# Vision tower with sequence attention and top-2 experts: a reordered prologue, and row attention with its steps in another order and on other engines

## What was changed

In the prologue, block 0 of group 0 is loaded alone and the other blocks are asked for when it has landed; block 0 of group 1 is asked for ahead of the late weights. The convolution of the first block takes all `x_hi*w_hi` matmuls first, then `w_lo`, then `x_lo`, each behind its own wait. Block 2 of group 0 and block 0 of group 1 are split on GpSimd instead of VectorE. In row attention, TensorE takes mix, products and turn in that order, with the turn four tiles ahead instead of three; ScalarE takes the exponential of a tile ahead of the move. The multiplication by the reciprocal goes from VectorE to GpSimd. `h_rows` and `n_rows` get 16 more columns for the logits: ScalarE writes the row's own logits, scaled by its deviation, into `h_rows`, and the one addition of the mix also adds the logits, which replaces the separate move and the separate additions of the logits.

```diff
+HW = CW + E
...
-            for j in range(NB):
-                load(0, j)
+            load(0, 0)
+            sp.wait_ge(raw_in[0], RAW)
+            load(0, 1)
+            load(0, 2)
             weight(gwkv, "ga_wkv", class_in)
             row("ga_ln_kv_g", class_in)
             weight(router, "w_router", class_in)
+            load(1, 0)
             weight(wq, "la_wq", late_in)
...
-            for g in (1, 2):
-                for j in range(NB):
-                    load(g, j)
+            for g, j in ((1, 1), (1, 2), (2, 0), (2, 1), (2, 2)):
+                load(g, j)
...
-            pool.wait_ge(lo_made, NB + 2)
+            split_lo(0, 2, begun=0)
+            split_lo(1, 0, begun=2)
             split_lo(1, 2)
...
+            pool.memset(n_rows[:, :, C:CW], 0.0).then_inc(pad_zero, 1)
...
+            def weight_rows(t):
+                pool.wait_ge(inverted, t + 1)
+                pool.tensor_scalar(s_slots[0:R, t % 4, :], s_slots[0:R, t % 4, :], soft2[0:R, t % 4, 2:3], None, ALU.mult)\
+                    .then_inc(weighted, 1)
...
+            for t in (0, 2, 4):
+                normal(t)
+            for t in range(LATE):
+                if t % 2 == 0 and t + 6 < LATE:
+                    normal(t + 6)
+                if t == LATE - 1:
+                    for late in (LATE, LATE + 2):
+                        normal(late)
+                weight_rows(t)
...
+            split_hi(0, 0)
             act.dma_start(col_vectors[:, :, :], a["cols"]).then_inc(fold_in, 16)
             act.dma_start(wkv[:, :, :], mpn(a["la_wkv"])).then_inc(fold_in, 16)
             act.dma_start(rows["la_ln_kv_g"][:, :],
                           a["la_ln_kv_g"].rearrange("(o c) -> o c", o=1).broadcast_to([P, C])).then_inc(fold_in, 16)
-            for j in range(NB):
-                split_hi(0, j)
+            split_hi(0, 1)
+            split_hi(0, 2)
...
-            def route_move(t):
-                act.wait_ge(added, t + 1)
-                act.activation(logit[0:R, t, :], ps[0:R, 4 + t % 2, C:C + E], ACT.Copy).then_inc(mix_routed, 1)
-            def attention(lot, between, end):
-                lo, hi = LOTS[lot][0], LOTS[lot][-1] + 1
-                if lot == 0:
-                    act.wait_ge(p2v, LOT_KNOWN[0])
-                    for t in (1, 3):
-                        normal(t)
-                    for t in range(3):
-                        rows_move(t)
-                for i in range(lo, end):
-                    if lot == 0 and i % 2 == 0 and i + 5 < hi:
-                        normal(i + 5)
-                    if i + 3 < hi:
-                        rows_move(i + 3)
-                    if lo + 4 <= i:
-                        route_move(i - 4)
...
-                    if i < hi:
-                        act.wait_ge(max_found, i + 1)
-                        act.activation(n_rows[0:R, i, C:C + E], ps[0:R, 2 + i % 2, R:R + E], ACT.Copy)\
-                            .then_inc(nw_moved, 1)
-                        act.activation(s_slots[0:R, i % 4, :], s_slots[0:R, i % 4, :], ACT.Exp, scale=-1.0,
-                                       bias=soft2[0:R, i % 4, 0:1], accum_out=soft2[0:R, i % 4, 1:2]).then_inc(exped, 1)
-                    between(i)
...
+            def weigh(t):
+                act.wait_ge(max_found, t + 1)
+                act.activation(h_rows[0:R, t, CW:HW], ps[0:R, 2 + t % 2, R:R + E], ACT.Copy, scale=row_std[0:R, t:t + 1])
+                act.activation(n_rows[0:R, t, CW:HW], ps[0:R, 2 + t % 2, R:R + E], ACT.Copy).then_inc(nw_moved, 1)
+                act.activation(s_slots[0:R, t % 4, :], s_slots[0:R, t % 4, :], ACT.Exp, scale=-1.0,
+                               bias=soft2[0:R, t % 4, 0:1], accum_out=soft2[0:R, t % 4, 1:2]).then_inc(exped, 1)
...
+            act.wait_ge(p2v, LOT_KNOWN[0] + 1)
+            normal(1)
+            rows_move(0)
+            normal(3)
+            rows_move(1)
+            rows_move(2)
+            normal(5)
+            rows_move(3)
+            for i in range(LATE):
+                weigh(i)
+                if i + 4 < LATE:
+                    rows_move(i + 4)
+                if i % 2 == 1 and i + 6 < LATE:
+                    normal(i + 6)
+                beside_early(i)
+            act.wait_ge(p2v, LOT_KNOWN[1] + 1)
+            normal(LATE + 1)
+            for t in LOTS[1]:
+                rows_move(t)
+            for t in LOTS[1]:
+                weigh(t)
...
-            pe.wait_ge(w_split, W_SPLIT)
+            def conv_first():
+                c, w = BLKS[0]
+                def mm(m, wt, xt, k, start=False, stop=False):
+                    return pe.matmul(ps[:, m, 0:w], wt[:, k, P * m:P * m + P], xt[:, k, c:c + w], start=start, stop=stop)
+                pe.wait_ge(w_split, 1)
+                pe.wait_ge(hi_made, 1)
+                for m in range(2):
+                    for k in range(KFULL):
+                        mm(m, w_hi, x_hi, k, start=(k == 0))
+                pe.wait_ge(w_split, W_SPLIT - 2)
+                for m in range(2):
+                    for k in range(KFULL):
+                        mm(m, w_lo, x_hi, k)
+                pe.wait_ge(w_split, W_SPLIT)
+                pe.wait_ge(lo_made, 1)
+                for m in range(2):
+                    for k in range(KFULL):
+                        mm(m, w_hi, x_lo, k)
+                    mm(m, w_hi, x_hi, KFULL)
+                    mm(m, w_hi, x_hi, KFULL + 1, stop=True).then_inc(conv_done, 1)
+            conv_first()
...
             def mix(t):
                 pe.wait_ge(weighted, t + 1)
+                if t == 0:
+                    pe.wait_ge(pad_zero, 2)
                 if t >= 2:
                     pe.wait_ge(added, t - 1)
-                    pe.wait_ge(mix_routed, t - 1)
                 pe.wait_ge(nw_moved, t + 1)
-                pe.matmul(ps[0:R, 4 + t % 2, 0:C + E], s_slots[0:R, t % 4, :], n_rows[0:R, t, :],
+                pe.matmul(ps[0:R, 4 + t % 2, 0:HW], s_slots[0:R, t % 4, :], n_rows[0:R, t, :],
                           start=True, stop=True).then_inc(mixed, 1)
-            def attention(lot, close, end):
-                lo, hi = LOTS[lot][0], LOTS[lot][-1] + 1
-                if lot == 0:
-                    for t in range(3):
-                        turn_rows(t)
-                    for t in range(2):
-                        products(t)
-                for i in range(lo, end):
-                    if i + 3 < hi:
-                        turn_rows(i + 3)
-                    if i + 2 < hi:
-                        products(i + 2)
-                    if lo <= i - 2 < hi:
-                        mix(i - 2)
-                    close(i)
...
+            for t in range(3):
+                turn_rows(t)
+            products(0)
+            turn_rows(3)
+            products(1)
+            for i in range(LATE):
+                if i >= 2:
+                    mix(i - 2)
+                if i + 2 < LATE:
+                    products(i + 2)
+                if i + 4 < LATE:
+                    turn_rows(i + 4)
+                early_close(i)
+            turn_rows(LATE)
+            turn_rows(LATE + 1)
+            mix(LATE - 2)
+            products(LATE)
+            turn_rows(LATE + 2)
+            mix(LATE - 1)
+            products(LATE + 1)
+            products(LATE + 2)
+            for t in LOTS[1]:
+                mix(t)
...
+            dve.tensor_tensor(w_lo[:, :, :], w_conv[:, 0:KFULL, :], w_hi[:, 0:KFULL, :].bitcast(F32), ALU.subtract)\
+                .then_inc(w_split, 1)
 
             dve.tensor_tensor(w_hi[:, KFULL + 1, :], w_conv[:, KFULL + 1, :], w_hi[:, KFULL + 1, :].bitcast(F32),
                               ALU.subtract).then_inc(w_split, 1)
-            dve.tensor_tensor(w_lo[:, :, :], w_conv[:, 0:KFULL, :], w_hi[:, 0:KFULL, :].bitcast(F32), ALU.subtract)\
-                .then_inc(w_split, 1)
-            dve.wait_ge(w_split, 3)
+            dve.wait_ge(w_split, 4)
...
-            split_lo(1, 0)
...
-            split_lo(0, 2)
...
+            def find_max(t):
+                dve.wait_ge(sums_done, t + 1)
+                if t >= 4:
+                    dve.wait_ge(mixed, t - 3)
+                dve.tensor_tensor_reduce(out=s_slots[0:R, t % 4, :], in0=ps[0:R, 2 + t % 2, 0:R],
+                                         in1=neg_mask[0:R, :], scale=-1.0, scalar=3e38, op0=ALU.add, op1=ALU.min,
+                                         accum_out=soft2[0:R, t % 4, 0:1]).then_inc(max_found, 1)
+            def invert(t):
+                dve.wait_ge(exped, t + 1)
+                dve.reciprocal(soft2[0:R, t % 4, 2:3], soft2[0:R, t % 4, 1:2]).then_inc(inverted, 1)
+            def add(t):
+                dve.wait_ge(nw_moved, t + 1)
+                dve.wait_ge(mixed, t + 1)
+                dve.tensor_tensor(h_rows[0:R, t, :], h_rows[0:R, t, :], ps[0:R, 4 + t % 2, 0:HW], ALU.add).then_inc(added, 1)
+                dve.wait_ge(added, t + 1)
+                row_stats(t)
...
```

(80 more changed lines are left out.)

43 lines of the change are left out of this document (12 added, 31 removed).

## The program it belongs to

```python
h = tok_ref(x, ...)                 # 128 images: 14x14 patch conv to 144 tokens of 256; windows of 9;
                                    # local attention in each window, 16 windows; a class row by global attention
h = concat([cls_tok, h], axis=1)    # 18 rows of 256 for each image
n = layernorm(h)
scores = einsum('bid,bjd->bij', n, n)
h = h + einsum('bij,bjd->bid', softmax(scores, axis=1), n)
n = layernorm(h)
g = softmax(n @ w_router)           # 16 experts, top 2 of each row, capacity 2 rows an expert and image
h = h + collect(expert_ffn(dispatch(n, g)))
```

## Where the time went without the edit

| | us |
|---|---|
| median of 3 runs (lowest to highest) | 753.88 (753.37 to 756.11) |
| the profiled execution, its span | 754.39, 752.9 |
| busy in the span: TensorE matmul, VectorE, ScalarE, GpSimd | 673.3, 499.9, 377.6, 282.1 |
| TensorE busy in 0 to 20, in 40 to 60, in 60 to 80 | 1.25, 13.45, 16.28 |
| granted TensorE clock in 600 to 620, in 645 to 665 | 0.68, 0.50 |

### Its profile

The page is one execution under the profiler, slowest core; times in us unless marked ns, Lnnn a source line. Parts: engine busy times, 40 slices in busy tenths (PEclk is TensorE's granted clock), DMA queues, the critical chain, the costliest instruction groups (busy, mean ns, idle before and its releaser), DMA issues.

```text
span 752.9 us, 15840 instructions
## 1 busy us (share of the span) xinstructions
PE 673.3 (89%) x5229; PEld 620.8 (82%) x5229; DVE 499.9 (66%) x1620; ACT 377.6 (50%) x785; POOL 282.1 (37%) x197
## 2 busy tenths in 40 slices
PE   0968999999999999999999999999996686179998
PEld 0967899999999999999999999999985554078877
DVE  3776676868677686866868676685784557861156
ACT  1343555555656555555555556555343433673343
POOL 2012544653556455365644536564001301340000
PEclk9999999999999999999999999999999779579999
DMA  9973072442616334271533517150040108300012
GB/s 246 239 176 114 1 201 75 127 127 69 188 26 176 83 112 133 62 192 36 162 99 96 138 57 195 52 145 9 1 118 13 32 0 240 96 1 1 0 44 84
DMA packets 56649, 74.67 MB, mean 99 GB/s; under 512 B 5203, under 2 KB 54055, under 8 KB 56615
## 3 DMA queue, kind: packets, MB, share of 16 engines
q1 hardware_dynamic: 55239, 72.80, 35.2%
q10 hardware_dynamic: 1376, 1.42, 0.7%
HBM read 69.34 MB, written 4.85 MB: 99 GB/s over the span
## 4 chain that ended last, share of the span: by engine, by line
PE 80%; DVE 7%; SPq 5%; ACT 3%; DMA 2%; issue 2%; POOL 0%; DVEq 0%
PE ps L792 29%; PE ps L949 9%; PE ps L979 9%; PE ps L941 5%; PE ps L1204 4%; SPq L338 3%; PE ps L831 3%; PE ps L855 2%; PE ps L1247 2%; PE ps L818 2%; PE ps L844 2%; PE ps L1216 2%; PE ps L1122 2%; PE ps L866 2%; PE ps L1132 2%
## 5 line engine op out<-in xcount | busy, mean ns | idle before, releaser
L464 POOL TENSOR_TENSOR x_lo<-x_raw,x_hi 128x1512 fp32r<-128x1512 f32 (+1 forms) x43 | 149.8, 3483 | 267.3 <-DVE patch L1465 107.3
L792 PE MATMUL ps<-x_hi,w_hi 128*128 128x378 f32 (+1 forms) x576 | 182.1, 360 | 22.5 <-DVE x_hi L1310 18.8
L792 PE MATMUL ps<-x_lo,w_hi 128*128 128x378 f32 (+1 forms) x384 | 132.8, 346 | 0.0
L792 PE MATMUL ps<-x_hi,w_lo 128*128 128x378 f32 (+1 forms) x384 | 132.3, 345 | 0.0
L792 PEld LDWEIGHTS ps<-x_hi,w_hi 128*128 128x128 f32 x576 | 106.9, 193 | 24.6 <-issue 20.1
L1561 DVE BATCH_NORM_STATS2 stats<-tok 126x6 f32<-126x256 f32 x160 | 63.1, 420 | 50.6 <-ACT tok L598 50.6
L949 PE MATMUL ps<-qk,pe_t 128*126 128x112 f32 x640 | 82.4, 271 | 0.0
L979 PE MATMUL ps<-spread,tok 126*128 126x112 f32 (+1 forms) x640 | 77.7, 276 | 2.4 <-DVE spread L1619 2.4
L979 PEld LDWEIGHTS ps<-spread,tok 126*128 126x128 f32 x640 | 73.8, 192 | 5.5 <-DVE spread L1619 5.4
L949 PEld LDWEIGHTS ps<-qk,pe_t 128*126 128x126 f32 x640 | 76.7, 190 | 0.0
L792 PEld LDWEIGHTS ps<-x_lo,w_hi 128*128 128x128 f32 x384 | 73.7, 192 | 0.5
(11 more groups left out here) (290 smaller groups left out, 1201.1 us busy)
## 6 DMA issues: line engine op xcount, KB each, us to landing
x_raw<-in_x SPq DMA_DIRECT2D x32, 756.0 KB
x_raw<-in_x SPq DMA_DIRECT2D x16, 792.0 KB
x_raw<-in_x SPq DMA_DIRECT2D x64, 94.5 KB
x_raw<-in_x SPq DMA_DIRECT2D x32, 112.2 KB
x_raw<-in_x SPq DMA_DIRECT2D x32, 99.0 KB
h_rows<-tower_rows SPq DMA_DIRECT2D x18, 127.0 KB
out_rows<-y_rows SPq DMA_DIRECT2D x18, 126.0 KB
tower_rows<-patch SPq DMA_DIRECT2D x16, 129.0 KB
```

The lines of the kernel that those rows point to most:

```text
L464: pool.tensor_tensor(x_lo[:, 0:KFULL, c:c + n], x_raw[:, 0:KFULL, c:c + n], x_hi[:, 0:KFULL, c:c + n].bitcast(F32), ALU.subtract).then_inc ...
L792: mm = pe.matmul(ps[:, m, 0:w], wt[:, k, P * m:P * m + P], xt[:, k, c:c + w], start=(i == 0), stop=(i == NPR - 1))
```

## Measured

| | before | after |
|---|---|---|
| median (lowest to highest), 11 runs each | 754.39 us (753.22 to 759.55) | 751.60 us (747.33 to 754.88) |
| the profiled execution, its span | 754.39, 752.9 | 748.31, 746.8 |
| TensorE, VectorE, ScalarE, GpSimd busy | 673.3, 499.9, 377.6, 282.1 | 669.4, 493.7, 379.1, 305.0 |
| the 16 early tiles' first normals start | 580.40 | 582.98 |
| first gate step (logits times the inverse deviation) starts | 646.25 | 640.62 |

The profiles part the gain by stage. From the first normals to the first gate step it took 65.9 us and takes 57.6, 8 us less, as forecast. But those normals start 2.6 us later, where 2 us earlier was forecast.

What follows compares the result with a forecast made beforehand. TensorE was taken as busy nine tenths of nearly every slice through the 16 groups, so gains before and after carry to the end: 753.9 - 2 (prologue) - 7 (row attention) - 1 (late tiles, gate) = 744 us, range 738 to 750.

Steps and rivals of the forecast that it cites:

- 0.7 us off each of some 8 iterations at half clock: Row attention: the move leaves TensorE's loop, saving 0.7 us in some 8 slow iterations, about 0.3 in 6 others; 7 us.
- the late tiles and the gate: End of row attention: the late tiles and the gate lose a serial step or two, 1 us.
- The step that failed: Prologue: block 1 of group 1 resumes at about 52.7 instead of 54.76, bound by its landing plus rounding; gain 2 us.
- A short gap in the transfers: Prologue loads: pixels of block 1 of group 1 land at 47.5 instead of 46.59, with a short transfer gap.
- Little of TensorE's early start at the end: Prologue: TensorE starts some 8 us sooner, but little remains at the end, as group 1's pixels lie behind the same bytes.
- Block 0 of group 1 lands earlier and frees the chain: Prologue: block 0, landing at 40.99, held up group 0's last moves; asked for earlier, it no longer does; part of 2 us.
- GpSimd's slower splits: Prologue, in the rival: GpSimd's 3.5 + 1.0 + 1.3 us a block against VectorE's 2.9, with a transfer gap, delay 3 us.
- The strongest rival in the forecast: Prologue 3 us later, GpSimd's weights on each mix's chain, row attention wins nothing: 757 us; no chance of its own given.

## Looking back

### Why half of the forecast came

**The main cause of the gain: the order of the steps in row attention.** The forecast took 0.7 us off each of some 8 iterations at half clock and 0.3 off 6 at full clock, 7 in all, and 1 us off the late tiles and the gate. The sum was right: the stretch from the first normals to the first gate step fell from 65.9 to 57.6 us. Its terms were not, so that the match is in part luck. At half clock an iteration fell from 3.3 to 3.7 us to between 2.3 and 3.3, and the granted clock over the whole stretch, which the forecast had left as it was, rose from 0.77 to 0.83. What the late tiles and the gate gave was not measured by itself. In the timeline the logits are now copied ahead of the move, and TensorE has the products and the mix to do while ScalarE moves. With only the order of the early tiles put back, on TensorE and ScalarE together, the stretch took 69.5 us (at a clock of 0.73) and the kernel 760.8, against 751.6 for the whole change, with intervals that don't touch. With the weights put back on VectorE they took 59.3 and 753.5, which is within the scatter: eight profiles with the same new row attention range from 55.3 to 59.6 us. With the new row attention and the old prologue the kernel took 744.9 us, 10.9 less than before, where 8 were forecast. In the profiles of these two 9.0 us lie in the stretch, and 1.9 ahead of it, where the programs are the same.

**The main cause of the miss: the new prologue, forecast to give 2 us, takes some 6.** That is 751.6 against 744.9, with intervals of the ratio that don't touch (0.9906 to 0.9960, and 0.9841 to 0.9874). Point by point:

- **The step that failed: that block 1 of group 1 waited, through block 0, for loads that the change brings earlier, and would resume 2 us sooner, near 52.7 us, bound by the landing of its own pixels.** The chain of the kernel before was misread. Ahead of the resumption at 54.76 us ScalarE was rounding block 2 of group 1, which had landed at 52.04, and only then moved the sums that TensorE waited for, 1.02 us long. In the kernel after that block landed at 51.61, so from there alone some 0.4 us was to be had and not 2. And the resumption came at 58.1 us, 3.3 later than before, though the pixels of block 1 had landed in time, at 46.4. What bound it was work on group 0 that the forecast had not followed: TensorE waited for VectorE's reduced sums until 50.5 us, where it had waited until 46.6, and behind them it took block 0 of group 1 and stood idle for only 0.33 us ahead of 58.1. VectorE's x_lo of block 1 began as late, at 55.2 instead of 51.3.
- **A short gap in the transfers.** It was not short, and it delayed what the forecast had not priced. Asking for block 0 alone and for the rest when it had landed left the transfer engines at 0.66 and 0.75 of their time in the first two windows of 10 us, where they had been at 0.83 and 1.08. They moved 205 GB/s in the first 20 us instead of 243: 0.76 MB less, or 3.2 us at 240 GB/s. Block 2 of group 0 and the router's weights came at 27.1 and 29.5 us instead of 25.6 and 27.3. By themselves, on the old prologue, the loads went with a time of 747.7 us against 744.9, and in a profile with first normals at 583.0 us, as late as with the whole change.
- **Little of TensorE's early start at the end.** Right in that nothing of it was left. The start came 5.7 us sooner and not 8, and the forecast left out that block 1 could not follow. It started at 29.85 us in the kernel after and at 29.88 before, so the start at 13.0 instead of 18.75 became a gap of 8 us, and the granted clock was 0.66 in 20 to 30 and 0.82 in 30 to 40: that is the level of 1.2 GHz for a part of each window, where the kernel before ran at 2.4 GHz from 22.4 us to past 40. The first matmuls of block 1 then came every 0.31 us instead of 0.17. The Trainium skill, in "TensorE: Matmul & The Clock Gate", Part 1, says that the clock is set by how busy TensorE has been recently. The trace agrees: the last matmuls of block 0 came every 0.18 us, and the recorded clock fell at 23.3 us, in the gap behind them.
- **Block 0 of group 1 lands earlier and frees the chain.** It did land earlier, but that was worth nothing. Where ScalarE was free to take it, it was there at 35.4 us instead of 41.0. In the kernel after, ScalarE's program puts it behind the moves of block 1, the second of which began at 40.2 instead of 36.0, as TensorE was late and slow, and so its rounding began at 40.55 instead of 40.99.
- **GpSimd's slower splits** stood only in the rival. They do hold VectorE up, by 3.1 us in one step, but they also take 2.8 us of work from it for each block; by themselves on the old prologue they left the time at 744.3 us.

In the profiles most of the price can be seen as time at the lower clock. The recorded clock of the first 105 us was 0.97 with the old prologue and the new row attention and 0.93 with the whole change; 0.04 of 105 us is 4.2 us, and the first normals start 4.5 us later. The other kernels, from 0.97 down to 0.85, lie within 2.1 us of the same line. This is a relation between profiles and not an experiment: a TensorE that waits more gets both, the wait and the lower clock, and GpSimd's splits alone had 0.93 in their profile without a price in the median of their runs.

What stays open is how the rest of the price, some 4 us behind the 2.8 of the loads, divides. With GpSimd's splits undone and block 1 ahead of the class weights the kernel still took 749.2 us. The early start of block 0 with its gap is the part that is left, but it was not run alone, and the interval of the loads' ratio (0.9829 to 0.9968) is wide: it overlaps that of the old prologue (0.9841 to 0.9874) and that of the whole change. So even the 2.8 us of the loads are likely and not certain, and the rest is argued, not shown.

The strongest rival in the forecast had row attention winning nothing because GpSimd's weights lie on the chain of each mix. They do, with 0.61 us for VectorE's 0.29, but the mix of a tile comes two iterations after its products, and between 583 and 636 us TensorE waited for them four times, 4.4 us in all. Its waits for ScalarE's copies of the logits fell in the same window from 9.9 us to 6.3.

### What to carry to other kernels

When the start of a kernel is bound by transfers, be slow to wait for the first block before asking for the next: here that went with 2.8 us more. Try first to keep the queue full and change only the order, and ask what else arrives later for it. An engine that starts earlier wins only if its second piece of work comes earlier too; look at what frees its accumulators and at the in-order program of the engine that does so. Before a gain is put on an earlier landing, read what the chain waited for just ahead of the work in question: here it was another block than the one that was moved up. In a pipeline of tiles, put the short result that another engine waits for ahead of the long move, and give the waiting engine work that is ready.

### What was not expected of the hardware

A VectorE instruction on a single column took 3.26 us where it takes 0.16, while GpSimd worked on two inputs in SBUF (the on-chip memory that the tiles lie in). The timeline of the kernel after:

```profile
42.21 3.61 POOL L469 TENSOR_TENSOR x_lo<-x_raw,x_hi 128x1584 fp32r<-128x1584 f32 x1 [7.75 <-ACT x_hi L546]
42.58 3.26 DVE L1302 TENSOR_TENSOR newton<-small 128x1 f32<-128x1 f32 x1
45.88 0.16 DVE L1304 SCALAR_TENSOR_TENSOR newton<-newton,small 128x1 f32<-128x1 f32 x1
45.97 1.02 POOL L473 TENSOR_TENSOR x_hi<-x_raw,x_hi 64x396 fp32r<-64x396 f32 x1
46.07 0.94 DVE L1306 SCALAR_TENSOR_TENSOR small<-newton,small 128x1 f32<-128x1 f32 x1
```

It ends when GpSimd's does, at 45.8, however little it has to do; the next one that falls in GpSimd's pause takes 0.16 again. The Trainium skill, in "SBUF — State Buffer", section "SBUF: two separate sides", says that VectorE with two SBUF inputs, or in a mode with two ports, and GpSimd lock one pair of ports for a whole instruction. The trace agrees: 3.26 us for a step with two SBUF inputs. On the old prologue with GpSimd's splits, two scalings together took 3.66 us (0.62 before), but a step that reads the accumulator, started while GpSimd worked, took 0.67.

The other is how far the clock scatters. Three of the kernels have the same prologue and differ only in row attention, behind 560 us. In their profiles the first normals start at 583.0 us (the whole change), 583.8 (old order of the early tiles) and 590.8 (weights on VectorE), with a granted clock in 80 to 100 us of 1.00, 0.94 and 0.66. A single profile of such a prologue can't price a part of 3 us; that holds for the readings of the prologue above as well, which say where time goes and not what a part costs.
